# Side work of a graph kernel spread over the gather loop: conversions, marks and a tiles every four groups

### What is the reference?

```python
def ref(x, src, dst, theta_w, theta_b, phi_w, phi_b):
    x_src = x[src]
    x_dst = x[dst]
    theta_x = (x_dst - x_src) @ theta_w.T + theta_b
    phi_x = x_src @ phi_w.T + phi_b
    e = jax.nn.relu(theta_x + phi_x)
    out = jax.ops.segment_max(e, dst, num_segments=x.shape[0])
    return jnp.where(jnp.isfinite(out), out, 0.0)

x = _layernorm(x + ref(x, src, dst, ...), axis=-1)
```

### What does the change do?

It changes at which groups the side jobs stand. The 51 early steps are spread over groups 8 to 208, one every four groups instead of every two. A conversion's transpose stands at 4e, its first copy and its product at 4e + 2, its last copy at 4e + 4. A mark's product stands at 5 + 4t and its signs on ScalarE at 8 + 4t; `row_of` has two buffers. An a tile is multiplied at 7 + 4t and its bias added at 10 + 4t, where both stood at 204 + t. x tiles are loaded four at a time from group 22 on, each load two groups after the last of the early rows whose place it takes.

```diff
@@ -40,14 +40,18 @@
     NG = len(START)
 
 
-    EARLY_GROUPS = [6 + 2 * e for e in range(EARLY)]
+    EARLY_GROUPS = [8 + 4 * e for e in range(EARLY)]
     EARLY_OF = {START[g]: e for e, g in enumerate(EARLY_GROUPS)}
-    CONVERT_AT = {2 * e: e for e in range(EARLY)}
-    MARK_AT = {4 + 4 * t: t for t in range(NT)}
-    EDGES_AT, ENDS_AT = 4 + 4 * NT, 8 + 4 * NT
-    A_AT = {204 + t: t for t in range(NT)}
+    TURN_AT = {4 * e: e for e in range(EARLY)}
+    TURNED_AT = {4 * e + 2: e for e in range(EARLY)}
+    CONVERTED_AT = {4 * e + 4: e for e in range(EARLY)}
+    MARK_AT = {5 + 4 * t: t for t in range(NT)}
+    SIGN_AT = {8 + 4 * t: t for t in range(NT)}
+    EDGES_AT, ENDS_AT = 8 + 4 * NT, 12 + 4 * NT
+    A_AT = {7 + 4 * t: t for t in range(NT)}
+    A_READY_AT = {10 + 4 * t: t for t in range(NT)}
     X_TILES = 4
-    X_AT = {112 + 8 * i: i for i in range((NT - 1) // X_TILES)}
+    X_AT = {EARLY_GROUPS[X_TILES * i + X_TILES - 1] + 2: i for i in range((NT - 1) // X_TILES)}
     EMPTIED = EARLY_GROUPS[-1] + 1
 
 
@@ -55,8 +59,8 @@
     KEPT = START[LATE]
     LATE_STEPS = STEPS - KEPT
     assert ENDS_AT < LATE
-    assert (NT - 1) % X_TILES == 0 and EMPTIED < min(X_AT) and max(X_AT) < NG
-    assert ENDS_AT < NG and max(A_AT) < NG and CONVERT_AT.keys() <= set(range(NG))
+    assert (NT - 1) % X_TILES == 0 and NT <= EARLY and EMPTIED < NG and max(X_AT) < NG
+    assert max(A_READY_AT) < LATE and max(SIGN_AT) < EDGES_AT and max(CONVERTED_AT) < LATE
 
 
     GATHERED = [k for k in range(STEPS) if k not in EARLY_OF]
@@ -110,7 +114,7 @@
         lo = sb("lo", [P, STEPS], BF16)
         signs = sb("signs", [P, STEPS], BF16)
         reached = sb("reached", [P, P], BF16)
-        row_of = sb("row_of", [P, P], BF16)
+        row_of = sb("row_of", [P, 2, P], BF16)
         p_col = sb("p_col", [P, 1], BF16)
         first_node = sb("first_node", [P, NT])
         last_node = sb("last_node", [P, NT])
@@ -278,8 +282,8 @@
                 if g in X_AT:
                     i = X_AT[g]
                     sp.dma_start(x_sb[:, i * X_TILES:(i + 1) * X_TILES, :], by_load[i]).then_inc(s_x, 16)
-                if g in A_AT and A_AT[g] + 2 * CHUNK - 2 < NT and A_AT[g] >= 2:
-                    load_tile(A_AT[g] + 2 * CHUNK - 2)
+                if g in A_AT and 3 <= A_AT[g] < NT - 2 * CHUNK + 3:
+                    load_tile(A_AT[g] + 2 * CHUNK - 3)
 
             out_tiles = out[0:(NT - 1) * P].rearrange("(t p) d -> p t d", p=P)
             for j, (t, n, slot) in enumerate(TAIL):
@@ -359,16 +363,14 @@
             act.wait_ge(s_const, 1)
             act.wait_ge(s_xrows, 16 * EARLY)
             for g in range(NG):
-                if g in CONVERT_AT:
-                    e = CONVERT_AT[g]
-                    if e:
-                        act.wait_ge(s_cb, e)
-                        nc.scalar.copy(early[:, e - 1, :], ps_b[:, 0, :]).then_inc(s_cbe, 1)
+                if g in CONVERTED_AT:
+                    e = CONVERTED_AT[g]
+                    act.wait_ge(s_cb, e + 1)
+                    nc.scalar.copy(early[:, e, :], ps_b[:, 0, :]).then_inc(s_cbe, 1)
+                if g in TURNED_AT:
+                    e = TURNED_AT[g]
                     act.wait_ge(s_ct, e + 1)
                     nc.scalar.copy(conv_t[:].rearrange("p k n -> p (k n)"), ps_t[:, 0, :]).then_inc(s_cte, 1)
-                if g == 2 * EARLY:
-                    act.wait_ge(s_cb, EARLY)
-                    nc.scalar.copy(early[:, EARLY - 1, :], ps_b[:, 0, :]).then_inc(s_cbe, 1)
 
                 if g == LATE:
                     break
@@ -378,8 +380,8 @@
                     act.wait_ge(s_hout[g % HELD], 16 * (g // HELD))
                 nc.scalar.copy(hist[:, slot:slot + n - 1, :], acc[:, at:at + n - 1, :]).then_inc(s_copied, 1)
 
-                if g in MARK_AT:
-                    t = MARK_AT[g]
+                if g in SIGN_AT:
+                    t = SIGN_AT[g]
                     act.wait_ge(s_dstrow, t + 1)
                     nc.scalar.activation(signs[:], dst_rows[:, 0:STEPS], ACT.Sign, bias=node_up[:, t:t + 1],
                                          scale=-1.0, accum_out=in_row[:, t:t + 1]).then_inc(s_inrow, 1)
@@ -418,35 +420,33 @@
             pe.wait_ge(s_const, 2)
             pe.wait_ge(s_xrows, 16 * EARLY)
 
-            def product(e):
-
-                pe.wait_ge(s_cte, e + 1)
-                if e:
-                    pe.wait_ge(s_cbe, e)
-                for k in range(KC):
-                    mm = pe.matmul(ps_b[:, 0, :], conv_t[:, k, :], diff_sb[:, k, :],
-                                   start=(k == 0), stop=(k == KC - 1))
-                mm.then_inc(s_cb, 1)
-
             for g in range(NG):
-                if g in CONVERT_AT:
-                    e = CONVERT_AT[g]
+                if g in TURN_AT:
+                    e = TURN_AT[g]
                     if e:
-                        product(e - 1)
+                        pe.wait_ge(s_cte, e)
                     for k in range(KC):
                         mm = pe.transpose(ps_t[:, 0, k * P:(k + 1) * P], early[:, e, k * P:(k + 1) * P], ident[:])
                     mm.then_inc(s_ct, 1)
-                if g == 2 * EARLY:
-                    product(EARLY - 1)
+                if g in TURNED_AT:
+                    e = TURNED_AT[g]
+                    pe.wait_ge(s_cte, e + 1)
+                    if e:
+                        pe.wait_ge(s_cbe, e)
+                    for k in range(KC):
+                        mm = pe.matmul(ps_b[:, 0, :], conv_t[:, k, :], diff_sb[:, k, :],
+                                       start=(k == 0), stop=(k == KC - 1))
+                    mm.then_inc(s_cb, 1)
                 if g in MARK_AT:
                     t = MARK_AT[g]
+                    mark = row_of[:, t % 2, :]
                     pe.wait_ge(s_rowof, t + 1)
                     if t:
                         pe.wait_ge(s_inrow, t)
                     for at, n in ((0, HALF), (HALF, STEPS - HALF)):
-                        pe.matmul(dst_rows[:, at:at + n], row_of[:], hi[:, at:at + n], start=True, stop=False)
-                        pe.matmul(dst_rows[:, at:at + n], row_of[:], lo[:, at:at + n], start=False, stop=True)
-                    pe.matmul(rows_of_nodes[:, t:t + 1], row_of[:], p_col[:], start=True,
+                        pe.matmul(dst_rows[:, at:at + n], mark, hi[:, at:at + n], start=True, stop=False)
+                        pe.matmul(dst_rows[:, at:at + n], mark, lo[:, at:at + n], start=False, stop=True)
+                    pe.matmul(rows_of_nodes[:, t:t + 1], mark, p_col[:], start=True,
                               stop=True).then_inc(s_dstrow, 1)
                 if g == EDGES_AT:
                     pe.wait_ge(s_edges, 1)
@@ -596,9 +596,9 @@
                     nc.vector.tensor_scalar(reached[:], cols_b[:], first_node[:, t:t + 1], None,
                                             ALU.is_ge).then_inc(s_reached, 1)
                     dve.wait_ge(s_reached, t + 1)
-                    if t:
-                        dve.wait_ge(s_dstrow, t)
-                    nc.vector.scalar_tensor_tensor(row_of[:], cols_b[:], last_node[:, t:t + 1], reached[:], ALU.is_lt,
+                    if t >= 2:
+                        dve.wait_ge(s_dstrow, t - 1)
+                    nc.vector.scalar_tensor_tensor(row_of[:, t % 2, :], cols_b[:], last_node[:, t:t + 1], reached[:], ALU.is_lt,
                                                    ALU.mult).then_inc(s_rowof, 1)
                 if g == EDGES_AT:
 
@@ -625,8 +625,8 @@
                 if g == EMPTIED:
                     dve.wait_ge(s_fold, STOP[g])
                     nc.vector.memset(x_sb[96:P, NT - 1, :], 0.0).then_inc(s_pad, 1)
-                if g in A_AT:
-                    t = A_AT[g]
+                if g in A_READY_AT:
+                    t = A_READY_AT[g]
                     dve.wait_ge(s_amm, t + 1)
                     nc.vector.tensor_tensor(a_sb[:, t, :], ps_a[t % 2][:, 0, :], bias[:], ALU.add).then_inc(s_aev, 1)
```

### Where does the old version spend its time?

One profiled execution on the slowest core, in us unless ns is written; L12 is line 12 of the kernel. 1 busy time (PEld: TensorE's weight loads), 2 busy tenths in 40 slices (PEclk: granted clock), 3 DMA queues, 4 the chain that ended last, 5 costly groups with the idle time before them and its releaser, 6 DMA issues.

```text
span 1080.4 us, 5969 instructions
## 1 busy us (share of the span) xinstructions
PE 328.2 (30%) x942; PEld 204.4 (19%) x953; DVE 524.9 (49%) x1191; ACT 274.1 (25%) x568; POOL 802.3 (74%) x840
## 2 busy tenths in 40 slices
PE   5923454343455431110111101111155555530000
PEld 5812232222233320000000000000133333310000
DVE  5014555455455544444444444444454444456798
ACT  2313333333333332221222222222111111110244
POOL 6777777777777777777777777777777777775773
PEclk9965556656555565555555555555555555555555
DMA  8976677776766666777667677677777777665465
GB/s 257 386 254 212 218 235 232 227 232 221 234 232 226 224 230 220 231 238 228 226 228 228 216 229 227 226 232 232 228 233 240 248 246 241 221 206 177 131 185 160
DMA packets 111584, 245.76 MB, mean 227 GB/s; under 512 B 19141, under 2 KB 51226, under 8 KB 111546
## 3 DMA queue, kind: packets, MB, share of 16 engines
q1 hardware_dynamic: 71130, 135.51, 34.9%
q0 software_dynamic: 39984, 109.21, 34.9%
q10 hardware_dynamic: 432, 0.66, 0.2%
HBM read 129.89 MB, written 115.45 MB: 227 GB/s over the span
## 4 chain that ended last, share of the span: by engine, by line
POOL 49%; issue 17%; DMA 17%; DVE 13%; PE 3%; ACT 1%; DVEq 0%; SPq 0%; POOLq 0%
POOL rows L315 47%; DMA rows<-b_table,idx 14%; DVE acc L582 4%; DVE hist L582 2%; DMA xt_sb<-in_xt 2%; DVE stats L692 1%; DVE a_sb L681 1%; DVE hist L689 1%; DVE a_sb L676 1%; PE acc L411 1%; POOL early L303 1%; DMA b_table<-rows 1%; PE ps_a L411 1%; PE ps_t L411 0%; DVE meanvar L695 0%
## 5 line engine op out<-in xcount | busy, mean ns | idle before, releaser
L315 POOL DMA_INDIRECT rows<-b_table,idx x731 | 696.5, 953 | 222.7 <-issue 205.3
L582 DVE SCALAR_TENSOR_TENSOR acc<-hist,reset,rows 128x256 f32<-128x256 f32 x201 | 99.2, 493 | 414.6 <-DMA rows<-b_table,idx 411.4
L379 ACT COPY hist<-acc 128x512 f32<-128x512 f32 x253 | 148.0, 585 | 587.7 <-DVE hist L582 587.6
L447 PE MATMUL ps_d<-hi,row_of 128*128 128x270 bf16 (+1 forms) x89 | 45.5, 511 | 410.5 <-DVE row_of L601 410.1
L582 DVE SCALAR_TENSOR_TENSOR hist<-acc,reset,rows 128x256 f32<-128x256 f32 x253 | 122.3, 483 | 26.2 <-DVE acc L582 0.5
L582 DVE SCALAR_TENSOR_TENSOR acc<-acc,reset,rows 128x256 f32<-128x256 f32 x253 | 124.7, 493 | 20.0 <-DMA rows<-b_table,idx 9.4
L462 PE MATMUL ps_a<-theta_sb,xt_sb 128*128 128x256 f32 x196 | 99.4, 663 | 88.3 <-DVE a_sb L631 88.3
L427 PE MATMUL ps_b<-diff_sb,conv_t 128*128 128x256 f32 x204 | 96.0, 620 | 36.2 <-ACT conv_t L368 36.2
L447 PEld LDWEIGHTS ps_d<-hi,row_of 128*128 128x128 bf16 x98 | 12.5, 128 | 491.2 <-DVE row_of L601 477.7
L462 PEld LDWEIGHTS ps_a<-theta_sb,xt_sb 128*128 128x128 f32 x196 | 57.6, 323 | 129.5 <-issue 120.5
L448 PE MATMUL ps_d<-lo,row_of 128*128 128x512 bf16 (+1 forms) x96 | 51.0, 531 | 55.8 <-DVE row_of L601 55.8
(11 more groups left out here) (120 smaller groups left out, 316.8 us busy)
## 6 DMA issues: line engine op xcount, KB each, us to landing
runmax<-hist SPq DMA_DIRECT2D x260, 384.0 KB, 2.9
rows<-b_table,idx POOLq DMA_INDIRECT x731, 3.3
b_table<-rows SPq DMA_DIRECT2D x7, 896.0 KB, 9.6
xt_sb<-in_xt SPq DMA_DIRECT2D x49, 128.0 KB, 3.6
early<-in_x SPq DMA_DIRECT2D x12, 512.0 KB
out<-hist SPq DMA_DIRECT2D x11, 512.0 KB, 3.0
xt_sb<-in_xt SPq DMA_DIRECT2D x7, 512.0 KB, 8.8
xt_sb<-in_xt SPq DMA_DIRECT2D x7, 384.0 KB, 7.8
```

Of the source, the lines that this page charges most:

```text
L315: pool.indirect_dma_start(out=rows[:, PLACE[k], :], out_offset=None, in_=b_table, in_offset=bass.IndirectOffsetOnAxis(ap=idx[:, k:k + 1], ...
L379: nc.scalar.copy(hist[:, slot:slot + n - 1, :], acc[:, at:at + n - 1, :]).then_inc(s_copied, 1)
L447: pe.matmul(dst_rows[:, at:at + n], row_of[:], hi[:, at:at + n], start=True, stop=False)
L582: nc.vector.scalar_tensor_tensor(new, former, reset[:, k:k + 1], row_at(k), ALU.min, ALU.max).then_inc(s_fold, 1)
```

### How long did it take before?

| | us |
|---|---|
| median of 3 runs (1079.39 to 1082.2) | 1081.36 |
| profiled execution, its own time | 1082.39 |
| its span | 1080.4 |
| busy: GpSimd (POOL) | 802.3 (74%) |
| busy: VectorE (DVE) | 524.9 (49%) |
| busy: TensorE (PE) | 328.2 (30%) |
| busy: ScalarE (ACT) | 274.1 (25%) |

### What was predicted before the run?

The prediction took GpSimd's 731 gathers, about 1.25 us each, to bound the loop, and the moved work to lie off that path. Its sum was 1081.4 + 0; it predicted 1081.0 us, 8 in 10 between 1078.0 and 1083.5.

### What happened to the run time?

Run time stayed within half a per cent, up by 0.20%.

| | before | after |
|---|---|---|
| median us of 23 runs each | 1081.53 (1079.39 to 1083.63) | 1084.19 (1081.09 to 1085.33) |
| ratio after to before, 95% interval | | 1.0020 (1.0014 to 1.0026) |
| profiled execution's own time | 1082.39 | 1085.47 |
| its span | 1080.4 | 1083.6 |

The change makes the kernel slower by 0.2%: 2.2 us by the ratio, 2.7 us by the two medians. That is small, but the interval of the ratio does not hold 1, and the median lies just above the range that was forecast.

What follows compares the result with a forecast made beforehand.

Steps and rivals of the forecast that it cites:

- GpSimd sets the pace: Gather loop: GpSimd alone bounds it, 731 gathers one behind another at about 1.25 us each, about 914 us.
- TensorE's moved work is off its path: Loop: transposes and products move on TensorE, which is busy 47 us of 100 in the first window; worth 0.
- the sum of zero: Whole kernel: no gather added or removed, side work moved on idling engines, tail unchanged; 1081.4 + 0.
- the overlap of VectorE with GpSimd: Gather loop: the one thing that can still move, gathers lasting 942 to 1207 ns; a few microseconds at most.
- chance of 91 per cent: Whole kernel: time changes by no more than 0.3%, against 4 per cent faster and 5 per cent slower.
- more distance between early rows is neutral: Early steps of the loop: 51 steps still come from early rows, no gather added or removed; worth 0.
- The strongest rival: Gather loop: row buffers run out or loads stretch gathers; 1 per cent, 1090 us; slower by over 0.3%: 5 per cent.
- the 18 row buffers run out: Gather loop: VectorE stands for a bias tile or converted row longer than the buffers' 22 us of gathers; 1090 us.
- the moved loads stretch the gathers: Gather loop: loads at their new places make gathers longer; 1 per cent of the loop would give 1090 us.

### Why was the prediction wrong?

**The main cause.** The kernel after is 0.2% slower (1084.19 against 1081.53 us, ratio 1.0020, interval 1.0014 to 1.0026) because VectorE's folds of early rows (the 51 rows that the loop converts itself) now start just ahead of GpSimd's gathers and hold them. GpSimd sets the pace with one gather every 1.25 us, and its gaps do not shrink when a gather is held (222.7 us in all, before and after), so each hold is paid in full. In the traces a fold that reads two SBUF operands and starts 0.36 to 0.10 us ahead of a gather keeps it from going on until the fold is done. Before, 3 of the 51 early folds did (0.24 us in all); after, 22 do (2.07 us). With the same folds at the same places but one operand in PSUM, the kernel after took 1080.90 us against 1081.23 for the kernel before, ratio 1.0000: the loss was gone. With 51 pairs of idle additions that nobody reads, put ahead of those folds to move them by 0.8 us, the kernel after ran at 0.9991 of the time of before, and the kernel before at 1.0023; other folds moved with them and have as large a part in it. The Trainium skill, page "SBUF — State Buffer", section "Who interferes with whom", states that a VectorE instruction with two SBUF inputs contends with a GpSimd instruction that reads SBUF, and that one with at most one SBUF input outside the 2-port modes does not. The trace agrees: an indirect gather that reads its row numbers from SBUF was stretched from 0.95 to 1.19 us by the first kind, and the folds with a PSUM source over a gather's start cost under 0.1 us together. The marks' `reached`, a bf16 operation with one SBUF input, held gathers too, by 0.5 us in all; whether it ran in a 2-port mode no trace here shows.

**Right: GpSimd sets the pace, and TensorE's moved work is off its path.** GpSimd's gaps came to 222.7 us before and after. TensorE's busy time from 850 to 900 us fell from 26.6 us to nothing while GpSimd stayed at 37.8 us, so that the a tiles no longer stand in the last fifth returned nothing there, as said. What was not right is "alone": GpSimd's own gathers get longer with what VectorE does.

**Wrong: the sum of zero.** The prediction counted work moved and waits removed, found no term on the path, and wrote 1081.4 + 0. The term that it put at nothing is the length of a gather, which depends on what VectorE does at its start: the early folds' holds rose from 0.24 to 2.07 us. It did name the overlap of VectorE with GpSimd and the gathers of up to 1207 ns, and called it a few microseconds, but gave it no sign and kept the upper bound at 1083.5 us. The two to three microseconds that came were enough to leave that range, by 0.7 us. Its chance of 91 per cent for a change within 0.3% did cover what happened; that is the size of the change and not its mechanism. The trace before held what was missing: 43 gathers of over 0.965 us, all with a fold or maximum of two SBUF operands or a mark under their start, and early folds that happened to stand 0.1 us and more behind one.

**Wrong: more distance between early rows is neutral.** The prediction read it as the same 51 rows at other places. In the old order, the group ahead of an early one itself followed an early one and started 3.73 us (median) behind its last gather; in the new order it starts at 2.97 us. By these medians that improvement moves the early fold, 1.74 us later, from 0.47 us behind a gather to 0.29 us ahead of the next.

**The strongest rival was another one.** The way to slower that the prediction priced at 1090 us had two forms. That the 18 row buffers run out did not happen: no gap of GpSimd between two gathers of the loop is longer than 0.32 us. That the moved loads stretch the gathers has the right effect and the wrong cause: the gathers did get longer, by 1.9 us and not by 1 per cent, but the loss went when the early folds read PSUM, with all loads where the change had put them.

**A true observation that was not the cause.** In the trace after, an instruction fetch, TensorE's by where the packets of its queue stand, fell beside the last store, which took 4.3 us instead of 2.0, and the scatter behind it started 1.7 us later behind VectorE's last maximum than in the trace before. The Trainium skill, page "Runtime: NRT & Kernel Launch", section "Instruction fetch mechanics", says that a sequencer refills its instructions in 16 KiB blocks through a DMA queue of its own; the packet of 0.02 MB fits. Eight idle transposes on TensorE moved it to 740 to 760 us and the store was at 2.0 us again, yet the kernel's ratio stayed at 1.0019; the same edit on top of the folds from PSUM gave 0.9998 against 1.0000. The traces' difference of 3.2 us was thus 1.7 us up to the last gather, which is the timed cause, and 1.5 us behind it that the timed runs don't show. Why it shows in profiled executions alone is open.

**Also open.** That the early groups' close pair of stores is what delays the next group by 0.7 us was not tried. How much of the 2 us comes from the a tiles' move and how much from the spacing isn't settled: with the a tiles' products, bias additions and loads put back alone, the kernel took 1082.94 us, ratio 1.0014 (1.0006 to 1.0023), between the two kernels. Why the gathers of some executions took 3 ns more than those of others, all along the loop, is open too.

### What carries over to other kernels?

When GpSimd's gathers set the pace, as here, moving VectorE's work is not free just because VectorE idles: look at the gathers that are longer than their median, and at which VectorE instruction lies over their start. Give the instructions that run there one operand in PSUM, or check their phase against the gathers; a schedule that merely shifts them can cost or return two or three microseconds, as it did here, with no change in work. And confirm a late wait seen in one profiled execution by timed runs before it is called a cause.

### What did the hardware show that I had not expected?

- A gather's hold depends on the order of starts. First folds of a group that began 0.09 us ahead of a gather or later cost it nothing and took up to 0.56 us themselves (in the last groups, whose folds write to SBUF, five held a gather from 0.083 to 0.094 us ahead); those that began 0.10, 0.13, 0.20 and 0.30 us ahead made the gather 0.24 to 0.26, 0.21 to 0.23, 0.15 to 0.16 and 0.05 to 0.06 us longer.
- More work made a kernel faster: 37 us of idle additions on VectorE took the kernel after from 1.0020 to 0.9991 of before, and the same additions took the kernel before to 1.0023.
- One instruction fetch of 0.02 MB went with a 256 KB store of 4.3 and 4.4 us in the two traces that had it beside that store, and with 2.0 us in the other six.
